# Second layer's node sums: every tile of sorted rows gathered once into a ring, and copied to pairs of tile and eight nodes

## The edit

Tiles are now fixed blocks of 128 sorted rows, 864 in all, and each is loaded and gathered once, four to a group, into a ring of eight groups. A tile can hold rows of several windows, and a window can lie in several tiles. The sort stage makes a table of the pairs of tile and window (at most 1,216; the loop still runs 1,216), with the place of each pair's tile in the ring, the group that must have landed, and for each group the quad after which its place is free. ScalarE copies the tile of each pair, edge row and node row together (200 words), to the quad's buffers, six quads ahead of TensorE; it waits for the ring, and VectorE and TensorE wait for its copies. SyncE issues one load for a group in place of one for a pair. Two loads of small tables are added, and some buffers of the second layer are freed earlier. The core of the diff:

```diff
@@ -58,11 +58,16 @@
 QUADS_D = -(-((E + BINS_D * (PAIR * P - 1)) // (PAIR * P)) // (QUAD // PAIR))
 SLOTS_D = QUADS_D * QUAD
 BATCH_S = 32
-SLOTS_S = -(-((E + -(-N // G) * (P - 1)) // P) // (2 * BATCH_S)) * (2 * BATCH_S)
 PADS = -(-(NT * P - E) // P) + 1
 ROWS_D = (SLOTS_D + max(PADS, 6 * QUAD)) * P
 LEAD_C = 8
 PAIRS_S = -(-((E + NB * (PAIR * P - 1)) // (PAIR * P)) // 8) * 8
+TILES_S = PAIRS_S * PAIR
+RING_S = 8
+GROUPS_S = TILES_S // QUAD
+GROUP_COLS = -(-GROUPS_S // P)
+SLOTS_S = -(-((E + NB * (P - 1)) // P + NB * (FINE - 1)) // (2 * BATCH_S)) * (2 * BATCH_S)
+assert GROUPS_S % RING_S == 0 and SLOTS_S <= 10 * P
 ROWS_S = (PAIRS_S * PAIR + max(PADS, QUAD) + 1) * P
...
@@ -371,17 +375,40 @@
                 v.link(nc.vector.tensor_scalar(last_i[:, 0, :], last_i[:, 0, :], sP, None, ALU.arith_shift_right))
                 v.done(nc.vector.tensor_copy(ends_h[0:CV, 1, :], last_i[0:CV, 0, :]))
 
+                v.done(nc.vector.tensor_copy(first_tile[:, :], start_i[:, 0, :]))
+                v.link(nc.vector.tensor_scalar(slots_i[:, RS], slots_i[:, RS], sP, None, ALU.arith_shift_right))
+                v.link(nc.vector.tensor_copy(slots[:, RS], slots_i[:, RS]))
+                v.link(nc.vector.tensor_tensor(slots[:, RS], slots[:, RS], first_tile[:, :], ALU.subtract))
+                v.link(nc.vector.tensor_tensor(slots[:, RS], slots[:, RS], hist[:, RS], ALU.min))
+                v.done(nc.vector.tensor_tensor_scan(upto[:, RS], slots[:, RS], total[:, RS], 0.0, ALU.add, ALU.add))
+                v.link(nc.vector.tensor_tensor(tile_step[:, :], first_tile[:, 1:ALL_S], first_tile[:, 0:BINS_S], ALU.subtract))
+                v.link(nc.vector.tensor_tensor(tile_step[:, :], tile_step[:, :], slots[:, 0:BINS_S], ALU.subtract))
+                v.link(nc.vector.tensor_scalar(tile_step[:, BINS_S - 1:BINS_S], tile_step[:, BINS_S - 1:BINS_S], float(TILES_S), None, ALU.add))
+
+                v.link(nc.vector.tensor_scalar(group_end[:, :], K["slot_f"][:, 0:GROUP_COLS], float(QUAD), float(QUAD - QUAD * RING_S), ALU.mult, ALU.add))
+                for c in range(GROUP_COLS):
+                    v.link(nc.vector.tensor_scalar(last_f[:, RS], first_tile[:, :], -1.0, group_end[:, c:c + 1], ALU.mult, ALU.add))
+                    v.link(nc.vector.scalar_tensor_tensor(last_f[:, RS], last_f[:, RS], 0.0, slots[:, RS], ALU.max, ALU.min))
+                    v.link(nc.vector.tensor_reduce(group_f[:, c:c + 1], last_f[:, 0:BINS_S], AX.X, ALU.add))
+                v.link(nc.vector.tensor_scalar(bin_i[:, 50:50 + GROUP_COLS], group_f[:, :], float(QUAD - 1), None, ALU.add))
+                v.link(nc.vector.tensor_scalar(bin_i[:, 50:50 + GROUP_COLS], bin_i[:, 50:50 + GROUP_COLS], QUAD.bit_length() - 1, None, ALU.arith_shift_right))
+                v.done(nc.vector.tensor_scalar(bin_i[:, 50:50 + GROUP_COLS], bin_i[:, 50:50 + GROUP_COLS], 1.0, None, ALU.add))
+
                 for c in range(10):
                     slot = K["slot_f"][:, c:c + 1]
                     v.done(nc.vector.tensor_scalar(junk[:, 0, 0:BINS_S], upto[:, 0:BINS_S], slot, None, ALU.is_le, ALU.add, accum_out=bin_f[:, c:c + 1]))
                     v.done(nc.vector.tensor_scalar(junk[:, 1, 0:BINS_D], upto[:, ALL_S:ALL_S + BINS_D], slot, None, ALU.is_le, ALU.add, accum_out=bin_f[:, 10 + c:11 + c]))
                     v.link(nc.vector.tensor_scalar(junk[:, 2, 0:NB], upto_c[:, 0:NB], slot, None, ALU.is_le, ALU.add, accum_out=bin_f[:, 30 + c:31 + c]))
-                    v.link(nc.vector.tensor_tensor_reduce(junk[:, 3, 0:BINS_S], junk[:, 0, 0:BINS_S], row_step[:, 0:BINS_S], 1.0, 0.0, ALU.mult, ALU.add, bin_f[:, 20 + c:21 + c]))
-                v.link(nc.vector.scalar_tensor_tensor(bin_f[:, 20:30], K["slot_f"][:, 0:10], float(P), bin_f[:, 20:30], ALU.mult, ALU.add))
+                    v.link(nc.vector.tensor_tensor_reduce(junk[:, 3, 0:BINS_S], junk[:, 0, 0:BINS_S], tile_step[:, :], 1.0, 0.0, ALU.mult, ALU.add, bin_f[:, 20 + c:21 + c]))
+                v.link(nc.vector.tensor_tensor(bin_f[:, 20:30], K["slot_f"][:, 0:10], bin_f[:, 20:30], ALU.add))
                 v.done(nc.vector.tensor_scalar(bin_i[:, 0:10], bin_f[:, 0:10], float(BINS_S - 1), float(G), ALU.min, ALU.mult))
                 v.done(nc.vector.tensor_scalar(bin_i[:, 10:20], bin_f[:, 10:20], float(BINS_D - 1), None, ALU.min))
-                v.done(nc.vector.tensor_scalar(bin_i[:, 20:30], bin_f[:, 20:30], float(ROWS_S - P), None, ALU.min))
+                v.done(nc.vector.tensor_scalar(bin_i[:, 20:30], bin_f[:, 20:30], float(TILES_S - 1), None, ALU.min))
                 v.done(nc.vector.tensor_scalar(bin_i[:, 30:40], bin_f[:, 30:40], float(NB - 1), None, ALU.min))
+                v.after()
+                v.link(nc.vector.tensor_scalar(bin_i[:, 40:50], bin_i[:, 20:30], QUAD.bit_length() - 1, None, ALU.arith_shift_right))
+                v.done(nc.vector.tensor_scalar(bin_i[:, 40:50], bin_i[:, 40:50], float(1 + RING_S), None, ALU.add))
+                v.done(nc.vector.tensor_scalar(bin_i[:, 20:30], bin_i[:, 20:30], QUAD * RING_S - 1, None, ALU.bitwise_and))
                 v.after()
                 nc.vector.memset(junk[:, 2, 0:1], 0.0).then_inc(keys_ready, 1)
...
@@ -1260,45 +1289,59 @@
         sb = lambda n, s, d=F32: ctx.enter_context(nc.sbuf_tensor(tag + "_" + n, s, d))
         ps = lambda n, s: ctx.enter_context(nc.psum_tensor(tag + "_" + n, s, F32))
         sem = ctx.enter_context(Semaphores(nc))
-        pay = [sb(f"edge_rows{q}", [P, QUAD, WORDS_S]) for q in range(QB)]
-        xg = [sb(f"node_rows{q}", [P, QUAD, D + 1]) for q in range(QB)]
+        XW = D + 1
+        RW = XW + WORDS_S
+        ring = sb("tile_rows", [P, RING_S * QUAD, RW])
+        xp = [sb(f"pair_rows{q}", [P, QUAD, RW]) for q in range(QB)]
+        xg, pay = [t[:, :, 0:XW] for t in xp], [t[:, :, XW:RW] for t in xp]
         eh = [sb(f"edge_by_node{r}", [P, QUAD, CH, G]) for r in range(RING)]
         loc = [sb(f"node_in_window{r}", [P, QUAD]) for r in range(RING)]
         z = [sb(f"outer{k}", [P, blocks, BATCH_S, G]) for k in range(2)]
         p_o = ps("p_outer", [P, PO, QUAD, 256])
         c_s, c_v = [ps(f"p_sums_s{k}", [P, 512]) for k in range(2)], [ps(f"p_sums_v{k}", [P, 512]) for k in range(2)]
-        pay_in = [sem(f"pay_in{q}") for q in range(QB)]
-        xg_in = [sem(f"xg_in{q}") for q in range(QB)]
+        pay_in = [sem(f"pay_in{r}") for r in range(RING_S)]
+        xg_in = [sem(f"xg_in{r}") for r in range(RING_S)]
+        ready, copied, act_seen = sem("ready"), sem("copied"), sem("act_seen")
+        LEAD = QB - 2
         cleared, built, outer, evacuated, contracted, added, pool_seen, loc_done, hot_done, pe_seen, sp_seen = (
             sem(n) for n in ("cleared", "built", "outer", "evacuated", "contracted", "added", "pool_seen", "loc_done", "hot_done", "pe_seen", "sp_seen"))
         with nc.Block() as block:
             @block.sync
             def _(sp):
-                regs = [sp.alloc_register(f"s_row{channels}_{s}") for s in range(QUAD)]
-                with sp.Fori(0, ITERS) as it:
-                    for q in range(QB):
-                        sp.reg_load(regs, rows_at[0:1, bass.ds(it * BATCH_S + QUAD * q, QUAD)])
-                        sp.wait_ge(built, it * QB + (q + 1))
+                with sp.Fori(0, GROUPS_S // RING_S) as it:
+                    for r in range(RING_S):
+                        g = it * RING_S + r
+                        free_now = sp.value_load(free_at[0:1, bass.ds(g, 1)], min_val=1, max_val=SLOTS_S // QUAD + 1)
+                        sp.wait_ge(copied, free_now)
                         sp.sem_inc(sp_seen, 1)
-                        sp.wait_ge(outer, it * QB + (q + 1))
+                        sp.wait_ge(ready, g + 1)
                         sp.sem_inc(sp_seen, 1)
-                        for s in range(QUAD):
-                            at = sp.snap(regs[s], min_val=0, max_val=ROWS_S - P)
-                            sp.dma_start(pay[q][:, s, :], K["rows_s"][bass.ds(at, P), :]).then_inc(pay_in[q], 16)
+                        sp.dma_start(ring[:, r * QUAD:(r + 1) * QUAD, XW:RW], K["rows_s"][bass.ds(g * (QUAD * P), QUAD * P), :].rearrange("(s p) w -> p s w", p=P)).then_inc(pay_in[r], 16)
 
             @block.gpsimd
             def _(pool):
-                with pool.Fori(0, ITERS) as it:
-                    for q in range(QB):
-                        pool.wait_ge(pay_in[q], it * (16 * QUAD) + 16 * QUAD)
-                        pool.sem_inc(pool_seen, 1)
-                        pool.wait_ge(outer, it * QB + (q + 1))
-                        pool.sem_inc(pool_seen, 1)
-                        for s in range(QUAD):
-                            pool.indirect_dma_start(xg[q][:, s, :], None, table,
-                                                    bass.IndirectOffsetOnAxis(ap=pay[q][:, s, S_DST:S_DST + 1].bitcast(U32), axis=0)).then_inc(xg_in[q], 16)
-                for q in range(QB):
-                    pool.wait_ge(xg_in[q], 16 * QUAD * ITERS)
```

(92 more changed lines are left out.)

## The program it belongs to

```
xs, xv = _split(node_features[col]); es, ev = _split(edge_attr_32)
s1 = einsum('ea,eb,abc->ec',   xs, es, W1)      v1 = einsum('ea,ebi,abc->eci', xs, ev, W3)
s2 = einsum('eai,ebi,abc->ec', xv, ev, W2)      v2 = einsum('eai,eb,abc->eci', xv, es, W4)
messages = concatenate([out_s(s1, s2), out_v(v1, v2)]) @ Wm + bm
agg = segment_sum(messages, row, num_segments=3125)
x = x + h + concatenate([h, agg]) @ Wu + bu
```

## Baseline

| | us |
|---|---|
| median of 3 runs (12,906.42 to 12,939.21) | 12,918.68 |
| the profiled execution | 12,919.77 |
| its span | 12,917.9 |
| first and last gather of the stage start at | 4,237.1 and 6,538.8 |
| TensorE matmuls busy, whole span | 8,950.0 (69%) |
| VectorE busy | 7,863.3 (61%) |
| GpSimd busy | 7,584.1 (59%) |
| ScalarE busy | 4,479.2 (35%) |

### Profiler output for the unedited kernel

How to read it: one execution, slowest core, us unless ns; L and a number is a source line. 1 busy time by engine, 2 the same in 40 slices (tenths; PEclk the granted TensorE clock), 3 DMA queues, 4 the chain that set the end, 5 groups by cost and what they waited for, 6 DMA issues and landing times. The chain is left out here.

```text
span 12917.9 us, 241272 instructions
## 1 busy us (share of the span) xinstructions
PE 8950.0 (69%) x60118; PEld 6267.6 (49%) x60119; DVE 7863.3 (61%) x25495; ACT 4479.2 (35%) x14978; POOL 7584.1 (59%) x12370
## 2 busy tenths in 40 slices
PE   2322222378887577777766777778888888888887
PEld 1000000166666344444444555437777777777776
DVE  5333333466666333333344555678999989999997
ACT  0000000045554111111112222006776677676765
POOL 2666666555554455555526665007777777777775
PEclk8555555588888677777767888979999999999998
DMA  4010000022222222222213332950000000000000
GB/s 133 25 25 25 25 25 24 18 55 58 56 56 50 61 55 55 55 56 57 56 46 80 80 81 65 169 104 22 21 21 21 21 21 21 21 21 21 21 21 22
DMA packets 904516, 604.08 MB, mean 47 GB/s; under 512 B 652893, under 2 KB 834355, under 8 KB 901720
## 3 DMA queue, kind: packets, MB, share of 16 engines
q0 software_dynamic: 235616, 359.73, 11.1%
q1 hardware_dynamic: 655992, 203.58, 8.8%
q10 hardware_dynamic: 12480, 35.51, 0.7%
HBM read 518.74 MB, written 79.56 MB: 46 GB/s over the span
## 5 line engine op out<-in xcount | busy, mean ns | idle before, releaser
L1298 POOL DMA_INDIRECT l1s_node_rows<-node_table,l1s_edge_rows x1216 | 1241.5, 1021 | 1152.9 <-DMA l1s_edge_rows<-rows_by_src 657.8
L558 PE MATMUL rank<-onehots,upper_h 128*128 128x427 f16 x812 | 409.3, 504 | 1668.7 <-remote 1009.4
L2374 POOL DMA_INDIRECT l_source_rows<-node_table,l_edge_rows x866 | 855.1, 987 | 970.9 <-DMA l_edge_rows<-rows_by_dst 716.2
L879 POOL DMA_INDIRECT l_source_rows<-node_table,l_edge_rows x880 | 872.6, 992 | 748.8 <-DMA l_edge_rows<-rows_by_dst 400.5
L1643 POOL DMA_INDIRECT l2s_node_rows<-node_table,l2s_edge_rows x864 | 863.7, 1000 | 611.2 <-issue 247.2
L578 POOL DMA_INDIRECT rows_by_src<-row_s,pos_i x812 | 783.4, 965 | 674.7 <-issue 402.0
L558 PEld LDWEIGHTS rank<-onehots,upper_h 128*128 128x128 f16 x812 | 83.8, 103 | 2214.4 <-remote 1166.6
L1409 ACT COPY l1s_outer<-l1s_p_outer 128x1024 f32<-128x1024 f32 x304 | 307.7, 1012 | 2043.0 <-remote 1607.1
L578 POOL DMA_INDIRECT rows_by_dst<-row_d,pos_i x812 | 782.1, 963 | 267.4 <-issue 265.0
L1329 DVE TENSOR_TENSOR l_sums_s<-l_sums_s,l1s_p_sums_s 128x8 f32 x1280 | 207.1, 162 | 1063.8 <-remote 617.8
L1380 PE MATMUL l1s_p_outer<-l1s_edge_by_node,l1s_node_rows 128*64 128x128 f32 x4864 | 553.2, 335 | 364.4 <-issue 303.5
(11 more groups left out here) (562 smaller groups left out, 27714.3 us busy)
## 6 DMA issues: line engine op xcount, KB each, us to landing
l_xv_by<-h_turned_l SPq DMA_DIRECT2D x120, 320.0 KB
l_source_rows<-node_table,l_edge_rows POOLq DMA_INDIRECT x1746
l_xs_by<-h_turned_l SPq DMA_DIRECT2D x40, 640.0 KB
l1s_edge_rows<-rows_by_src SPq DMA_DIRECT2D x1216, 19.5 KB
l1s_node_rows<-node_table,l1s_edge_rows POOLq DMA_INDIRECT x1216
rows_by_src<-pad_rows_s ACTq DMA_DIRECT2D x16, 1053.0 KB
l2s_edge_rows<-rows_by_src SPq DMA_DIRECT2D x216, 78.0 KB
l_edge_rows<-rows_by_dst SPq DMA_DIRECT2D x220, 72.0 KB
```

The costliest lines, as they stand in the source:

```text
L558: nc.tensor.matmul(to, K["upper_h"][:, way, :], hots[:, (t - STREAMS) % TPC, :], start=False, stop=False, skip_group_check=True)
L879: pool.indirect_dma_start(xg[k][:, s, :], None, K["table0"], bass.IndirectOffsetOnAxis(ap=pay[k][:, s, D_SRC:D_SRC + 1].bitcast(U32), axis ...
L1298: pool.indirect_dma_start(xg[q][:, s, :], None, table, bass.IndirectOffsetOnAxis(ap=pay[q][:, s, S_DST:S_DST + 1].bitcast(U32), axis=0)).t ...
L2374: pool.indirect_dma_start(xg[u][:, s, :], None, K["table0"], bass.IndirectOffsetOnAxis(ap=pay[u][:, s, D_SRC:D_SRC + 1].bitcast(U32), axis ...
```

## Expected

TensorE, starved by gathers, was taken to pace the second layer's node sums; 380 us saved on 352 gathers, less 40 us for copies and 15 us for tables, net about 325 us, gave 12,595 us, between 12,290 and 12,850.

## Timing with the edit

Change in run time: -3.1%.

The changed kernel took 12,508.8 us, median of 8 runs (12,456.97 to 12,544.97), against 12,910.49 us of the kernel before (8 runs): a ratio of 0.9688, 95% interval 0.9668 to 0.9708. It is 402 us faster; forecast were 12,595 us and a saving of about 325 us. The profiled execution spans 12,497.4 us. Its own lines from the page: the span, busy time of the engines with share and instructions, and three of the costliest groups, to be set beside the earlier trace rows.

The account below looks back on a forecast made before the run.

Parts of the forecast that it names:

- TensorE sets the pace of the stage, the gathers stand ahead of it, and GpSimd's idle time is that of a full ring: Second layer's node sums: gathers stand about six quads ahead, GpSimd idles on the full ring, and TensorE paces the stage.
- The gathers, not waits for their data, are what slows TensorE's matmuls down: Second layer's node sums: 9 matmuls started in 3 us beside three gathers, 17.5 per us after the last gather.
- The rival: Node sums: starving independent of gather count, all copies between TensorE's quads, 304 times 1.8 us, 13,480 us; slower got 0.10.
- The gathers starve TensorE of instructions: Second layer's node sums: TensorE, not busy with matmuls, lacks instructions because of the gathers; 1314 us of a 2294 us stage.
- 1.08 us for each gather: Node sums: 1314 us beyond the matmuls' 980 us, over 1216 gathers; 352 fewer gathers save 380 us.
- The floor: Node sums: about 17,140 matmuls at 17.5 per us need 980 us of the stage's 2294 us.
- 380 less 40: Node sums: 380 us saved by 352 fewer gathers, less 40 us added by ScalarE's copies.
- Fewer loads go with it: Node sums: payload packets fall in the same ratio as the gathers, with no separate saving counted.
- Copies 40 us: Node sums: ScalarE's four copies per quad, about 0.45 us each, stretch TensorE's fast bursts, adding 40 us.
- Tables 15 us: Sort stage: building the tables adds some 25 vector operations at about 0.57 us, 15 us.

## Review

### Why the prediction was right

Main cause: the indirect gathers slow TensorE, and the change issues 352 fewer of them in the stage that makes the second layer's node sums. Leaving out all 864 gathers of the changed kernel takes that stage from 1,931 to 1,151 us and the kernel from 12,509 to 11,708 us, with every load, copy and matmul in place. Leaving out a fourth of the gathers in the kernel before, and nothing else, takes it from 12,892 to 12,453 us.

- *TensorE sets the pace of the stage, the gathers stand ahead of it, and GpSimd's idle time is that of a full ring.* Right. After the change the ring is still ahead, TensorE starts 3,600 matmuls in 400 us in place of 2,874, and with a constant in place of the gathered rows it starts 6,144.
- *The gathers, not waits for their data, are what slows TensorE's matmuls down.* Right, and narrower than I put it. With plain loads of the same bytes the stage takes 1,161 us (issued by SyncE) and 1,168 us (issued by GpSimd, on the gathers' queue); with the indirect instruction and the addresses of rows 0 to 127 it takes 2,008 us. It is the indirect form, not bytes, queue or scattered rows. The rival, that the slowing does not depend on the number of gathers, is out: 304 fewer gathers in the kernel before saved 439 us.
- *The gathers starve TensorE of instructions.* Not shown. In a slow stretch of the changed kernel matmuls start 1.43 us apart inside a quad, and in one of the kernel with rows 0 to 127 0.74 us apart inside a contraction, where the kernel has no wait; what is lacking in a gap the traces do not show. The Trainium skill, "Runtime: NRT & Kernel Launch", section "Instruction fetch mechanics", has instructions fetched in blocks of 16 KiB at a cost that is mostly hidden. The trace agrees with the size (82 packets and 1.34 MB on the instruction queue in 800 us of the changed kernel). The packets themselves take no longer beside gathers: 82 of them are 0.7% of 16 engines' 800 us, and 135 beside GpSimd's plain loads 1.2%, about 1.1 us each in both. Whether the gaps wait for that fetch stays open.
- *1.08 us for each gather.* The number lies among the measured prices, in part by luck, for two errors pull opposite ways. The floor, 980 us for the stage without gathers, was too low: it came from a pace of 17.5 matmuls per us, read in the 20 us after the last gather, and without gathers the changed kernel runs at 15.4 in 400 us and needs 1,151 us. Over that floor the 1,216 gathers of before cost (2,339 - 1,151) / 1,216 = 0.98 us each. But a mean is not the price of those left out: the first 304 left out gave 1.45 us each, and the 912 left cost (1,886 - 1,151) / 912 = 0.81 us each. The stage became 2,339 - 1,931 = 408 us shorter, with the copies in it; the prediction had 380 less 40. This is the term that was mis-sized, and the saving was larger for it.
- *Fewer loads go with it.* A small part: 0.20 us for each load left out, 60 us for 304.
- *Copies 40 us.* Of that size, as far as it was measured: 38 us by the length of the stage without them, in one trace of each, 77 us (23 to 132) by the times. A copy took 0.355 us and not 0.45.
- *Tables 15 us.* Less: the 19 vector operations that make up most of it stand in the trace from 122.5 to 131.1 us, about 9 us. The stage begins 18 us later, but its beginning does not size the tables: with the same sort as before it lies between 4,249.8 and 4,266.7 us in three kernels, with the new one between 4,260.1 and 4,310.9 us in six.

What stays open: the prices of the parts, 352 gathers at 1.45 us and 352 loads at 0.20 us less 77 us for copies and 9 us for tables, add up to about 490 us, and 402 were measured. The price of 1.45 us is that of every fourth gather of the kernel before, and no run shows that it holds for the 352 gathers of the change. The 864 that are left cost (1,931 - 1,151) / 864 = 0.90 us each, more than the 0.81 us of 912 in the kernel before, so the price does not follow their number alone. The changed kernel issues them in groups of four, the kernel with 912 in groups of three; that may be why, and was not tried. Both 0.81 and 0.98 use the floor of the changed kernel, since the kernel before was not run without gathers.

### What to carry to other kernels

Where an engine shows no wait and still runs at half its pace, compare stretches with and without each other engine's work. Here matmuls per us beside gathers and after the last gather priced the saving within 80 us before the change was made. An indirect gather can cost TensorE about as much time (0.81 to 1.45 us here) as it keeps the engine that issues it busy (1.05 us), even far ahead of its use; so gather a row once and copy it on an idle engine (four copies of 0.355 us to a quad here), or use plain loads where the addresses allow. Take the pace without the disturbance from a stretch that has all the other work of the stage in it, not from its tail.

### What was not expected of the hardware

An indirect DMA of 128 rows slows another engine's instructions while a plain DMA of the same 82 KB (128 rows of 161 words of 4 bytes), on the same queue, with the same 48 packets, does not: 3,600 against 6,042 matmuls in the same 400 us of the stage. In the slow stretches shown, matmuls start 1.43 us apart in the sums over edges and 0.74 us apart in the contraction with the weights. Such stretches also take the granted clock down, from 1.00 to 0.50, the lower of its two levels (1.2 of 2.4 GHz): in the changed kernel it is 1.00 from 5216 to 5220 us, when the slow stretch begins, 0.50 from 5224 to 5228 us, and still 0.50 from 5227.5 to 5230.5 us, when TensorE is busy all the time again, and 1.00 from 5232 us. So the first matmuls after a stretch run at half speed too. The mean clock of the stage was 0.74 with 1,216 gathers, 0.78 with 864 and 0.93 with none.
